# Long convolutions of a Hyena layer on one core: 64 groups written out, a ring of seven Toeplitz tiles filled during the input projection, an eighth of their zeros not loaded

## The chip, the core and the metric

The kernel runs on one core of a Trainium2 chip. The core has a matrix engine (TensorE, PE in the profile, with its weight loads as PEld), a vector engine (VectorE, DVE), a scalar engine (ScalarE, ACT), a general one (GpSimd, POOL), and SyncE (SP), which here only issues DMAs. Each engine runs its own instruction stream and waits for the others by semaphores. Sixteen DMA engines move data between the main memory (HBM) and the on-chip memory SBUF; TensorE writes to another on-chip memory, PSUM. The metric is the device time of one execution in microseconds (us), lower is better.

## The reference, cut to what matters

The kernel computes eight layers one after the other on 32 sequences of 256 steps with 128 channels. The change touches one of them, the fifth, a Hyena layer of order 2:

```python
res = _depthwise_conv3((u @ w_in.T + b_in).transpose(0, 2, 1), conv_w, conv_b)
res = res.reshape(B, ORDER + 1, D, L)            # B = 32, D = 128, L = 256, ORDER = 2
x, v = res[:, :-1], res[:, -1]
h = _hyena_filter(...)                           # ORDER x D x L: one filter per channel and order
for n in range(ORDER):
    y = irfft(rfft(v, 2 * L) * rfft(h[n], 2 * L))[..., :L]   # causal convolution over time
    v = y * x[:, n]
return v.transpose(0, 2, 1) @ w_out.T + b_out
```

## The kernel before

`build` runs a list of layers. Each layer is one or more blocks; at the end of a block all engines meet at a barrier. The Hyena layer (`hyena`, from L1191) has three blocks.

**Input projection** (L1214 to L1279). For each of the 32 sequences VectorE normalises x (L127), TensorE transposes it (L1261), ScalarE copies it to SBUF (L1251), TensorE multiplies it with three shifted weights (L1271), and VectorE adds the bias and writes the result to the SBUF tile `g` (L1236). SP has nothing to do in this block.

**Convolutions** (L1281 to L1381). The 128 channels are cut in groups of four, so there are 32 groups for each order and 64 in all. For one group:
- SP loads a Toeplitz tile (L1306). The filters lie in HBM with 128 zeros ahead of the 256 taps of each channel. Partition p of the tile gets the 256 values that begin p places further on, for four channels: 128 partitions x 4 channels x 256 numbers, 512 KB. The lower partitions begin inside the zeros.
- GpSimd copies the group's four channels of v out of `g` into the tile `vg` (two instructions, L1320).
- TensorE convolves (`convolve`, L1334): eight matrix products of a 128 x 32 piece of `vg` with 256 or 128 columns of the Toeplitz tile, into PSUM. The trace has two records for each of them.
- ScalarE copies PSUM to `conv`, backwards in time within each half (two instructions, L1361).
- TensorE transposes it (`turn`, two instructions, L1343), and VectorE multiplies with x and writes v back to `g` (two instructions, L1378).

All tiles have four places (`RING`), the Toeplitz tile too. The groups run in hardware loops of four groups, and each engine's loop waits at each place for the semaphore of that place. TensorE's order within a loop is convolve(0), convolve(1), turn(0), convolve(2), turn(1), convolve(3), turn(2), turn(3). SP may load place u again when TensorE has convolved the group that was in it, so at most four loads are under way. GpSimd begins the second order only when VectorE has finished the whole first order (L1311 to L1314).

**Output projection** (L1383 to L1444). For each sequence GpSimd copies v, TensorE transposes it (L1416), ScalarE copies it, TensorE multiplies with the output weight (L1425) and adds the bias by a product with a single row (L1426), and VectorE adds it to x (L156) and takes statistics (L151).

Of the kernel before, what the change touches and what calls it, by code (L numbers as in the profile page):

```python
# [19 lines left out]
ACT = mybir.ActivationFunctionType  # L20
# [1170 lines left out]
def hyena(core, filters):  # L1191
# [10 lines left out]
    GR, RING = C // 4, 4  # L1202
    with ExitStack() as ctx:
# [4 lines left out]
        ps = core.psum  # L1208
        zeroed = sem("zeroed")
        normed, xT_ps, xT_sb, p_ps, p_sb = (pair(n) for n in ("normed", "xT_ps", "xT_sb", "p_ps", "p_sb"))  # L1210

        toep_in, v_in, conv_ps, conv_sb, turned, gated = (
            pair(n) + pair(n + "2") for n in ("toep_in", "v_in", "conv_ps", "conv_sb", "turned", "gated"))
        with ExitStack() as ctx2:  # L1214
            block = ctx2.enter_context(nc.Block())

# [7 lines left out]
            def _(dve):  # L1224
# [15 lines left out]
                norm(0, 1)  # L1240
                pipelined(dve, B // 2, step)
# [39 lines left out]
        with ExitStack() as ctx2:  # L1281
            sb2 = lambda n, shape: ctx2.enter_context(nc.sbuf_tensor("hyena_" + n, shape, F32))
            toep = sb2("toep", [P, RING, 4, L])
# [3 lines left out]
            n_k = GR // RING  # L1287
            v_at = 2 * C

            def group(ap4, at):  # L1290

                return ap4[:, :, :, bass.ds(at, 4)].rearrange("p h b j -> p h j b")

            def toeplitz(o, k, u):
                base = filters[o, 0, PAD - P + 1:PAD]
                return bass.AP(filters.tensor, base.offset + (k * 4 * RING + 4 * u) * (PAD + L),
                               [[1, P], [PAD + L, 4], [1, L]])

            @block.sync
            def _(sp):  # L1300
                for o in range(H_ORDER):
                    with sp.Fori(0, n_k) as k:
                        kk = k + o * n_k
                        for u in range(RING):
                            sp.wait_ge(conv_ps[u], done(kk))
                            sp.dma_start(toep[:, u], toeplitz(o, k, u)).then_inc(toep_in[u], 16)  # L1306

            @block.gpsimd
            def _(pool):
                prime(pool, v_in)  # L1310
                for o in range(H_ORDER):  # L1311
                    if o:
                        for u in range(RING):
                            pool.wait_ge(gated[u], done(o * n_k))  # L1314
                    with pool.Fori(0, n_k) as k:
                        kk = k + o * n_k
                        for u in range(RING):
                            pool.wait_ge(conv_ps[u], done(kk))
                            for half in range(2):
                                last = pool.tensor_copy(vg[:, u, half], g[:, half, :, bass.ds(k * 4 * RING + 4 * u + v_at, 4)]  # L1320
                                                        .rearrange("p b j -> p j b"))
                            last.then_inc(v_in[u], 1)

            @block.tensor
            def _(pe):
                prime(pe, conv_ps, turned)
                with pe.Fori(0, H_ORDER * n_k) as k:
                    def convolve(u):
                        pe.wait_ge(toep_in[u], 16 * (k + 1))
                        pe.wait_ge(v_in[u], done(k + 1))  # L1330
                        pe.wait_ge(conv_sb[u], done(k))
                        for half in range(2):
                            for j in range(4):
                                last = pe.matmul(ps[32 * j:32 * j + 32, u, half * P:L], vg[:, u, half, j, :],  # L1334
                                                 toep[:, u, j, 0:L - half * P], start=(half == 0), stop=(half == 1),
                                                 skip_group_check=True)
                        last.then_inc(conv_ps[u], 1)

                    def turn(u):
                        pe.wait_ge(conv_sb[u], done(k + 1))  # L1340
                        pe.wait_ge(gated[u], done(k))
                        for half in range(2):
                            last = pe.transpose(ps[:, RING + u, half * P:(half + 1) * P],  # L1343
                                                conv[:, u, half * P:(half + 1) * P], core.col("ident"))
                        last.then_inc(turned[u], 1)

                    for u in range(RING):
                        convolve(u)
                        if u:
                            turn(u - 1)  # L1350
                    turn(RING - 1)

            @block.scalar
            def _(act):
                prime(act, conv_sb)
                with act.Fori(0, H_ORDER * n_k) as k:
                    for u in range(RING):
                        act.wait_ge(conv_ps[u], done(k + 1))
                        act.wait_ge(turned[u], done(k))
                        for half in range(2):  # L1360
                            last = act.activation(conv[:, u, half * P:(half + 1) * P],  # L1361
                                                  backwards(ps[:, u, half * P:(half + 1) * P]), ACT.Copy)
                        last.then_inc(conv_sb[u], 1)
# [760 lines left out]
```

## Time and profile before

| what | value |
|---|---|
| three runs, median | 2371.2 us |
| lowest and highest | 2371.1 and 2371.37 us |
| the profiled execution | 2375.42 us |
| its span, the time that the profile covers | 2373.6 us |
| mean granted TensorE clock in the span | 0.881 |
| input projection in the span | about 1311 to 1448 us |
| convolutions | about 1448 to 1564 us |
| output projection | about 1565 to 1670 us |

The profile shows one execution. Its rows give busy times of the engines, the granted clock of TensorE as a share of its full speed, and for DMA the share of the 16 engines that is busy (it can come out a little over 1, as packets overlap) and the GB/s that they move. "Idle before, releaser" says how long an engine stood still before a group of instructions and what ended it. The median of the plain runs is 2.4 us under the span and 4.2 us under the profiled execution's own time.

### The profile page before, as it was taken

What the parts mean: (1) busy time and instruction counts of PE and PEld (TensorE: products, weight loads), DVE (VectorE), ACT (ScalarE), POOL (GpSimd) and SP (SyncE); (2) the same over time, 40 slices, a digit from 0 to 9 for tenths busy, and PEclk for the clock granted to TensorE, in tenths of its full rate; (3) what the DMA queues carried; (4) which work ended last, traced back from release to release, by engine and by line L of the source; (5) the groups of instructions that cost most, each with busy time, mean ns of one, the idle gap of its engine ahead of it and who ended that gap; (6) DMA issues with size and microseconds to landing.
All of it is one profiled execution on the core that took longest, in us unless ns stands there. A gap on an engine that the chain in (4) does not pass through costs nothing. (4 is left out here: it accounts for less than half of the span.)

```text
span 2373.6 us, 43359 instructions
## 1 busy us (share of the span) xinstructions
PE 1824.0 (77%) x15377; PEld 1237.1 (52%) x15377; DVE 1514.8 (64%) x3266; ACT 1069.1 (45%) x1931; POOL 140.6 (6%) x232
## 2 busy tenths in 40 slices
PE   2399996666657888566662897789896999999796
PEld 1144443455544665355442554357664667676574
DVE  3555554899976888699995333432572677777675
ACT  0288886545443231354541101211672555555385
POOL 0000000000002333000000002411000000000000
PEclk9999998878878999788885899965895999999998
DMA  4000000000000000000004005920000000000002
GB/s 168 7 2 2 2 2 1 0 0 0 0 1 1 1 1 1 1 0 0 0 0 142 0 0 179 300 87 0 0 0 1 2 2 2 2 2 2 2 0 71
DMA packets 53124, 58.35 MB, mean 25 GB/s; under 512 B 1280, under 2 KB 50688, under 8 KB 52736
## 3 DMA queue, kind: packets, MB, share of 16 engines
q1 hardware_dynamic: 50880, 52.30, 7.1%
q10 hardware_dynamic: 2112, 4.19, 0.5%
q8 instruction: 95, 1.56, 0.3%
q14 instruction: 37, 0.30, 0.0%
HBM read 47.71 MB, written 8.78 MB: 24 GB/s over the span
## 5 line engine op out<-in xcount | busy, mean ns | idle before, releaser
L422 ACT ACTIVATE spike_w<-banks 128x1024 f32<-128x1024 f32 x256 | 244.7, 1025 | 45.5 <-PE banks L457 44.4
L744 PE MATMUL banks<-weights,fp_xq 128*128 128x128 f32 x128 | 35.7, 434 | 190.5 <-DVE fp_xq L550 190.5
L151 DVE BATCH_NORM_STATS2 st<-x (+1 forms) x640 | 140.0, 281 | 33.9 <-DMA x<-scratch 16.6
L1732 DVE TENSOR_REDUCE gqa_nmx<-banks 128x2 f32<-128x256 f32 x128 | 54.3, 424 | 149.3 <-PE banks L1921 149.3
L1812 ACT ACTIVATE gqa_pr<-banks 128x768 f32<-128x768 f32 x128 | 103.7, 810 | 93.4 <-PE banks L1932 88.6
L471 PE MATMUL banks<-spike_w,spike_vp 128*32 128x256 f32 x2048 | 138.1, 388 | 3.1 <-ACT spike_w L422 1.4
L1271 PE MATMUL banks<-taps_w,hyena_xnT 128*128 128x384 f32 x384 | 131.6, 494 | 0.0
L752 PE MATMUL banks<-wguT,fp_xqT 128*128 128x352 f32 x256 | 125.9, 581 | 7.2 <-DVEq L645 3.8
L744 PEld LDWEIGHTS banks<-weights,fp_xq 128*128 128x128 f32 x128 | 22.9, 217 | 198.2 <-DVE fp_xq L550 198.2
L1746 DVE RECIPROCAL gqa_total<-gqa_total 128x128 f32<-128x128 f32 x128 | 119.9, 941 | 7.7 <-ACT gqa_total L1818 7.7
L1531 DVE SCALAR_TENSOR_TENSOR ternary_hl<-banks,ternary_hr 128x512 fp32r<-128x512 f32 x128 | 86.1, 691 | 52.6 <-ACT ternary_hr L1569 52.6
L753 PE MATMUL banks<-wguT,fp_xqT 128*128 128x352 f32 x256 | 112.6, 526 | 0.0
L771 PEld LDWEIGHTS banks<-wdT,fp_hqT 128*128 128x128 f32 (+1 forms) x768 | 100.3, 200 | 19.8 <-ACT fp_hqT L710 7.1
L771 PE MATMUL banks<-wdT,fp_hqT 128*128 128x128 f32 (+1 forms) x768 | 101.7, 284 | 5.5 <-DVE x L651 3.6
L156 DVE TENSOR_TENSOR x<-x,banks 128x256 f32<-128x256 f32 (+1 forms) x96 | 38.6, 402 | 93.3 <-PE banks L1426 76.5
L763 PE MATMUL banks<-weights,fp_hq 128*128 128x128 f32 (+1 forms) x384 | 77.0, 356 | 25.5 <-DVE fp_hq L550 25.3
L1271 PEld LDWEIGHTS banks<-taps_w,hyena_xnT 128*128 128x128 f32 x384 | 71.8, 193 | 44.4 <-issue 2.4
L1569 ACT ACTIVATE ternary_hr<-banks 128x512 fp32r<-128x512 f32 x128 | 76.5, 598 | 35.3 <-PE banks L1609 29.6
L1378 DVE TENSOR_TENSOR hyena_g<-banks,hyena_g 128x128 f32 x128 | 47.3, 431 | 69.0 <-PE banks L1343 69.0
L1236 DVE TENSOR_TENSOR hyena_g<-banks,proj_bias 128x768 f32 (+1 forms) x32 | 30.7, 958 | 88.7 <-PE banks L1271 88.7
L1733 DVE TENSOR_REDUCE gqa_nmx<-banks 128x2 f32<-128x512 f32 x128 | 87.1, 680 | 0.0
L856 DVE TENSOR_TENSOR window_prod<-window_qk 128x768 f32<-128x768 f32 x64 | 75.7, 1222 | 15.3 <-ACT window_v L932 15.3
(260 smaller groups left out, 4531.5 us busy)
## 6 DMA issues: line engine op xcount, KB each, us to landing
hyena_toep<-filters SPq DMA_DIRECT2D x64, 512.0 KB, 5.5
raw_weights<-in_wr SPq DMA_DIRECT2D x1, 4596.0 KB, 13.4
x<-in_x SPq DMA_DIRECT2D x4, 1024.0 KB, 15.3
scratch<-x SPq DMA_DIRECT2D x4, 1024.0 KB, 9.9
out<-x SPq DMA_DIRECT2D x1, 4096.0 KB, 15.9
weights<-in_wf SPq DMA_DIRECT2D x1, 1032.5 KB, 15.5
filters<-filter_h SPq DMA_DIRECT2D x1, 384.0 KB, 2.4
x<-scratch ACTq DMA_DIRECT2D x4, 0.5 KB, 10.6
```

The lines of the kernel that those rows point to most:

```text
L151: dve.bn_stats(self.st[:, k * 2 + u, half, :], self.x[:, k * 2 + u, half, :])
L422: act.activation(w[:, u % RING, 2 * half:2 * half + 2, :, :].rearrange("p g m n -> p (g m n)"), banks_of(u, half).rearrange("p a n -> p (a ...
L471: last = pe.matmul(outs[32 * g:32 * g + 32, :], vp[:, s % 2, mh, UNITS * g + j, :], w[:, u % RING, g, mh, :], start=(j == 0 and mh == 0), ...
L752: pe.matmul(gate[:, half, :], xT_half, core.wguT[:, 0:FFN], start=True, stop=True)
L753: last = pe.matmul(up[:, half, :], xT_half, core.wguT[:, FFN:2 * FFN], start=True, stop=True)
L763: last = pe.transpose(out[0:n], hflat[:, half * FFN + f0:half * FFN + f0 + n], ident)
L771: last = pe.matmul(y[u][:, half * C:(half + 1) * C], hqT[0:n, u, t, half * P:(half + 1) * P], core.wdT[0:n, t, :], start=(t == 0), stop=(t ...
L1271: last = pe.matmul(ps[:, 2 + 2 * u + half, 0:3 * C], xnT[:, u, a:a + P], core.taps_w[:, t, :], start=(t == 0), stop=(t == 2))
L1531: dve.scalar_tensor_tensor(out=hl[:, f, :], in0=hidden[f], scalar=0.0, in1=hr[:, f, :].bitcast(F32), op0=ALU.max, op1=ALU.subtract).then_i ...
L1733: dve.tensor_reduce(nmx[:, n % 2, 1, heads], X2[:, :, P:ROW], AX, ALU.max, negate=True).then_inc(maxed, 1)
L1746: last = dve.reciprocal(total[:, n % 2, cols], total[:, n % 2, cols])
L1812: act.activation(pr[:, n % 2, u], Y2, ACT.Exp).then_inc(expd, 1)
```

## The change

The convolution block is rewritten, and the loads of its Toeplitz tiles begin one block earlier. Cut to its core; the first `@block.sync` and the `memset` stand in the block of the input projection, and of the loops over `groups` the first is SP's, the second GpSimd's, the third TensorE's:

```diff
-    GR, RING = C // 4, 4
+    GR, RING, HELD = C // 4, 4, 7
+    groups = range(H_ORDER * GR)
...
+        toep = sb("toep", [P, HELD, 4, L])
...
+        def load_toeplitz(sp, n):
+            base = filters[n // GR, 0, PAD - P + 1:PAD]
+            at, r = base.offset + 4 * (n % GR) * (PAD + L), n % HELD
+            for low, skip in ((0, P // 2), (P // 2, 0)):
+                sp.dma_start(toep[low:low + P // 2, r, :, skip:],
+                             bass.AP(filters.tensor, at + low + skip, [[1, P // 2], [PAD + L, 4], [1, L - skip]])
+                             ).then_inc(toep_in[r], 16)
...
+            @block.sync
+            def _(sp):
+                for n in groups[:HELD]:
+                    load_toeplitz(sp, n)
...
                 norm(0, 0)
                 norm(0, 1)
+                dve.memset(toep[0:P // 2, :, :, 0:P // 2], 0.0)
                 pipelined(dve, B // 2, step)
...
-                for o in range(H_ORDER):
-                    with sp.Fori(0, n_k) as k:
-                        kk = k + o * n_k
-                        for u in range(RING):
-                            sp.wait_ge(conv_ps[u], done(kk))
-                            sp.dma_start(toep[:, u], toeplitz(o, k, u)).then_inc(toep_in[u], 16)
+                for n in groups[HELD:]:
+                    sp.wait_ge(conv_ps, n + 1 - HELD)
+                    load_toeplitz(sp, n)
...
+                for n in groups:
+                    reach(pool, conv_ps, n + 1 - RING)
+                    reach(pool, gated, n + 1 - GR)
+                    for half, v in enumerate(channels(n, H_ORDER)):
+                        last = pool.tensor_copy(vg[:, n % RING, half], v)
+                    last.then_inc(v_in, 1)
...
+                def convolve(n):
+                    pe.wait_ge(toep_in[n % HELD], 32 * (n // HELD + 1))
...
+                for n in groups:
+                    convolve(n)
+                    if n:
+                        turn(n - 1)
+                turn(groups[-1])
...
-                        for half in range(2):
-                            last = act.activation(conv[:, u, half * P:(half + 1) * P],
-                                                  backwards(ps[:, u, half * P:(half + 1) * P]), ACT.Copy)
+                    act.activation(conv[:, u, :].rearrange("p (h t) -> p h t", h=2),
+                                   ps[:, u, 0:L].rearrange("p (h t) -> p h t", h=2)[:, :, ::-1],
+                                   ACT.Copy).then_inc(conv_sb, 1)
```

In words:
- The Toeplitz tile has seven places and is allocated for the whole layer. The first seven groups are loaded during the input projection.
- Each group is loaded by two DMAs of 64 partitions each. The one for partitions 0 to 63 leaves out their first 64 columns, which are zeros; VectorE sets these columns to zero once. So 448 KB are loaded for a group instead of 512.
- There are no loops in the block any more: the 64 groups are written out for every engine, with one counting semaphore for each kind of step.
- GpSimd may begin the second order's group n when VectorE has finished the first order's group of the same channels.
- ScalarE's copy is one instruction for a group instead of two.

SP's instructions, where the places are the end of the re-layout of x and the beginning of the Hyena layer. Before (ISA, REGISTER_ALU and the branches are the loop's own; each ISA carries a wait):

```order
L1064 DMA scratch<-x 128x8x256 x4
L1052 UNCONDITIONAL_BRANCH
L1299 UNCONDITIONAL_BRANCH
L1302 UNCONDITIONAL_BRANCH
L1302 ISA
L1306 ISA
L1306 DMA hyena_toep<-filters 128x4x256
L1306 ISA
L1306 DMA hyena_toep<-filters 128x4x256
```

Changed, at the same place (`L1226` ends the block of the input projection, `L1310` begins the convolutions):

```order
L1222 DMA hyena_toep<-filters 64x4x192
L1222 DMA hyena_toep<-filters 64x4x256
L1222 DMA hyena_toep<-filters 64x4x192
L1222 DMA hyena_toep<-filters 64x4x256
L1226 UNCONDITIONAL_BRANCH
L1310 UNCONDITIONAL_BRANCH
L1222 DMA hyena_toep<-filters 64x4x192
L1222 DMA hyena_toep<-filters 64x4x256
```

Fourteen of these DMAs now stand ahead of the barrier and 114 behind it; before, all 64 stood behind it.

TensorE's instructions over one round of four groups. Before (L1334 convolves, L1343 transposes):

```order
L1334 MATMUL banks<-hyena_toep,hyena_vg 32x256 x4
L1334 MATMUL banks<-hyena_toep,hyena_vg 32x128 x4
L1343 MATMUL banks<-weights,hyena_conv 128x128 x2
L1334 MATMUL banks<-hyena_toep,hyena_vg 32x256 x4
L1334 MATMUL banks<-hyena_toep,hyena_vg 32x128 x4
L1343 MATMUL banks<-weights,hyena_conv 128x128 x4
L1327 REGISTER_ALU
L1327 COMPARE_AND_BRANCH
```

Changed (L1335 convolves, L1345 transposes):

```order
L1335 MATMUL banks<-hyena_toep,hyena_vg 32x256 x4
L1335 MATMUL banks<-hyena_toep,hyena_vg 32x128 x4
L1345 MATMUL banks<-weights,hyena_conv 128x128 x2
L1335 MATMUL banks<-hyena_toep,hyena_vg 32x256 x4
L1335 MATMUL banks<-hyena_toep,hyena_vg 32x128 x4
L1345 MATMUL banks<-weights,hyena_conv 128x128 x2
```

The two turns at the loop's end have moved apart, so that one turn stands behind each convolution, and the loop's own instructions are gone.

## Rows read from the trace of the kernel before

**Rows 1.** The page's part 2: busy tenths in 40 slices of 59.3 us.
```profile
PEclk9999998878878999788885899965895999999998
DMA  4000000000000000000004005920000000000002
```
**Rows 2.** Windows: input projection, two halves of the convolutions, output projection.
```profile
core 0: us, PE busy (x) PEld busy (x) DVE busy (x) ACT busy (x) POOL busy (x), PEclk, DMA share, GB/s
1310.00:1448.00 138.00, 134.48 (x448) 79.84 (x448) 48.05 (x100) 12.30 (x32) 0.14 (x2) 0.97 0.00 0
1448.00:1506.00 58.00, 41.21 (x574) 20.95 (x574) 22.35 (x60) 13.94 (x63) 23.42 (x64) 0.94 1.00 301
1506.00:1564.00 58.00, 42.71 (x580) 21.71 (x578) 24.79 (x68) 14.57 (x66) 23.41 (x64) 0.94 0.94 279
1564.50:1660.00 95.50, 94.49 (x295) 68.02 (x296) 24.31 (x85) 13.27 (x60) 12.74 (x32) 0.50 0.00 0
```
**Rows 3.** Waits, 1446 to 1566 us: who waited <- for whom, us, times, longest.
```profile
POOL hyena_vg L1320 <- PE banks L1334: 52.8, 49, 3.2
PE banks L1334 <- DMA hyena_toep<-filters: 25.1, 40, 6.2
...
PE banks L1334 <- POOL hyena_vg L1320: 2.1, 1, 2.1
```
**Rows 4.** Timeline at the first loads and the first convolution.
```profile
1448.44 6.68 SPq L1306 DMA_DIRECT2D hyena_toep<-filters  x5
1449.01 2.73 POOL L1320 COPY hyena_vg<-hyena_g 128x128 f32 x8 [137.66 <-PEq L266]
...
1453.01 2.38 PE L1334 MATMUL banks<-hyena_toep,hyena_vg 128*32 128x256 f32 x24 [6.19 <-DMA hyena_toep<-filters]
```
**Rows 5.** Timeline at the end of the convolutions.
```profile
1561.36 0.86 PE L1334 MATMUL banks<-hyena_toep,hyena_vg 128*32 128x256 f32 x16 [0.88 <-DMA hyena_toep<-filters]
...
1562.15 0.44 PE L1343 MATMUL banks<-weights,hyena_conv 128*128 128x128 f32 x2
...
1562.77 1.39 DVE L1378 TENSOR_TENSOR hyena_g<-banks,hyena_g 128x128 f32 x4 [1.37 <-PE banks L1343]
```
**Rows 6.** DMA queues, 1460 to 1500 us: packets, MB, share of 16 engines.
```profile
q1 hardware_dynamic: 12516, 12.43, 102.4%
```
**Rows 7.** The same of 2355 to 2372 us, the store of the result (512 B packets).
```profile
q1 hardware_dynamic: 7760, 3.97, 82.3%
```
**Rows 8.** TensorE's timeline, 1444 to 1462 us and its two clock levels.
```profile
1457.80 0.69 PE L1343 MATMUL banks<-weights,hyena_conv 128*128 128x128 f32 x2
...
1459.30 0.44 PE L1343 MATMUL banks<-weights,hyena_conv 128*128 128x128 f32 x2
1459.94 0.44 PE L1343 MATMUL banks<-weights,hyena_conv 128*128 128x128 f32 x2 [0.21 <-ACT hyena_conv L1361]
```
**Rows 9.** VectorE's timeline at the start of the input projection.
```profile
1313.02 0.60 DVE L127 TENSOR_SCALAR hyena_xn<-x,mean,rstd 128x128 f32<-128x128 f32 x2 [0.27 <-PE banks L1261]
1320.26 0.96 DVE L1236 TENSOR_TENSOR hyena_g<-banks,proj_bias 128x768 f32<-128x768 f32 x1 [6.64 <-PE banks L1271]
```
**Rows 10.** TensorE's timeline at the same place.
```profile
1313.54 6.69 PE L1271 MATMUL banks<-taps_w,hyena_xnT 128*128 128x384 f32 x12
1320.06 0.38 PE L1261 MATMUL banks<-weights,hyena_xn 128*128 128x128 f32 x2
```
**Rows 11.** Instructions of line L1306: ns min/median/max.
```profile
L1306 SPq DMA_DIRECT2D hyena_toep<-filters x64: 372/373/398, 1448.4 to 1556.2; - x64
```
**Rows 12.** DMA queues, 1850 to 2230 us, where TensorE's code is written out too.
```profile
q8 instruction: 41, 0.67, 0.7%
```
**Rows 13.** Window of the same stretch.
```profile
1850.00:2230.00 380.00, 353.29 (x5112) 264.34 (x5113) 272.34 (x522) 196.20 (x342) 0.00 (x0) 1.00 0.01 2
```
**Rows 14.** Window of the kernel's first loads, rows of 8 to 37 KB.
```profile
2.00:12.00 10.00, 0.00 (x0) 0.00 (x0) 0.00 (x0) 0.00 (x0) 0.00 (x0) 1.00 0.89 379
```
**Rows 15.** Window of the last 3.3 us of the convolutions.
```profile
1561.10:1564.40 3.30, 1.66 (x20) 0.81 (x20) 1.68 (x5) 0.45 (x2) 0.00 (x0) 1.00 0.00 0
```

More of the change, by code:

```diff
@@ L1286, in hyena, with channels @@
             block = ctx2.enter_context(nc.Block())
[L1287 to L1297, printed above, removed]
+            def channels(n, part):
+                at = part * C + 4 * (n % GR)
+                return [g[:, half, :, at:at + 4].rearrange("p b j -> p j b") for half in range(2)]
@@ L1308, in _ @@
             @block.gpsimd
             def _(pool):
[L1310 to L1318, printed above, removed]
-                            for half in range(2):
-                                last = pool.tensor_copy(vg[:, u, half], g[:, half, :, bass.ds(k * 4 * RING + 4 * u + v_at, 4)]
-                                                        .rearrange("p b j -> p j b"))
-                            last.then_inc(v_in[u], 1)
+                for n in groups:
[4 more added lines that the diff above has]
+                    last.then_inc(v_in, 1)
@@ L1324, in _ @@
             @block.tensor
             def _(pe):
[L1326 to L1351, printed above, removed]
@@ new lines, in convolve @@
+                def convolve(n):
+                    u = n % RING
+                    pe.wait_ge(toep_in[n % HELD], 32 * (n // HELD + 1))
+                    reach(pe, v_in, n + 1)
+                    reach(pe, conv_sb, n + 1 - RING)
+                    for half in range(2):
+                        for j in range(4):
+                            last = pe.matmul(ps[32 * j:32 * j + 32, u, half * P:L], vg[:, u, half, j, :],
+                                             toep[:, n % HELD, j, 0:L - half * P], start=(half == 0),
+                                             stop=(half == 1), skip_group_check=True)
+                    last.then_inc(conv_ps, 1)
@@ new lines, in turn @@
+                def turn(n):
+                    u = n % RING
+                    reach(pe, conv_sb, n + 1)
+                    reach(pe, gated, n + 1 - RING)
+                    for half in range(2):
+                        last = pe.transpose(ps[:, RING + u, half * P:(half + 1) * P],
+                                            conv[:, u, half * P:(half + 1) * P], core.col("ident"))
+                    last.then_inc(turned, 1)
+                for n in groups:
+                    convolve(n)
+                    if n:
+                        turn(n - 1)
@@ L1353, in _ @@
+                turn(groups[-1])
             @block.scalar
             def _(act):
[L1355 to L1360, printed above, removed]
-                            last = act.activation(conv[:, u, half * P:(half + 1) * P],
-                                                  backwards(ps[:, u, half * P:(half + 1) * P]), ACT.Copy)
-                        last.then_inc(conv_sb[u], 1)
+                for n in groups:
+                    u = n % RING
+                    reach(act, conv_ps, n + 1)
+                    reach(act, turned, n + 1 - RING)
+                    act.activation(conv[:, u, :].rearrange("p (h t) -> p h t", h=2),
+                                   ps[:, u, 0:L].rearrange("p (h t) -> p h t", h=2)[:, :, ::-1],
+                                   ACT.Copy).then_inc(conv_sb, 1)
@@ L1365, in _ @@
             @block.vector
             def _(dve):
[L1367 to L1381 removed]
+                for n in groups:
+                    reach(dve, turned, n + 1)
+                    reach(dve, v_in, n + 1)
+                    y = ps[:, RING + n % RING, 0:L].rearrange("p (h j b) -> p h j b", h=2, j=4)
+                    for half, (v, x) in enumerate(zip(channels(n, H_ORDER), channels(n, n // GR))):
+                        last = dve.tensor_tensor(v, y[:, half], x, ALU.mult)
+                    last.then_inc(gated, 1)
```

19 lines of the change are left out of this document (2 added, 17 removed).

## The prediction

> **What bounds the kernel now.** I read the page's slices first [rows 1]. The layer that changes lies in slices 22 to 28. There the DMA row, which is at zero for most of the kernel, stands at 9 and 2 after the 5, and TensorE's clock falls to 6 and 5 right behind it. The windows put this into stages [rows 2]. The input projection is bound by TensorE: busy 134.48 of 138 us, DMA share 0.00. In the convolutions TensorE is busy 41.21 of 58 us, VectorE and GpSimd about 23, ScalarE 14, and the DMA engines 1.00 and then 0.94. So the convolutions are bound by the loads of the Toeplitz tiles. The output projection is bound by TensorE again (94.49 of 95.5 us) at a clock of 0.50, the lower of its two levels. The waits agree [rows 3]: TensorE's long idle times before a convolution end with a DMA (25.1 us in 40 of them) and one with GpSimd (2.1 us, where the second order begins). GpSimd's 52.8 us are waits for TensorE and cost nothing by themselves.
>
> The rate per group follows from two ends. SP issues the first load at 1448.44 and TensorE can begin at 1453.01, 4.6 us later [rows 4]; the last convolution begins at 1561.36 [rows 5]. One group's own transfer is about 1.7 us of the 4.6, so 2.8 us is the way there and back (issue, first byte, semaphore). (1561.36 - 1448.44 - 2.8) / 64 = 1.72 us for a group of 512 KB.
>
> **The loads after the change.** Packets of 1 KB took 40 x 16 x 1.024 / 12516 = 52.4 ns of an engine [rows 6], packets of 512 B took 17 x 16 x 0.823 / 7760 = 28.8 ns [rows 7]. A packet of 768 B, between them, is taken at 40.6 ns. Half of a group's 512 data packets become that short, so a group's time falls to (52.4 + 40.6) / (2 x 52.4) = 0.887 of 1.72, 1.53 us, and a second semaphore write adds some 0.01: 1.54 us. The ends are 1.73 us (packets cost by number, no gain) and 0.875 x 1.72 = 1.50 us (cost by bytes). I take 1.54, since the packet rows show a fixed part of only some 5 ns.
>
> **The head start.** Seven groups are loaded under the input projection, where the DMA engines do nothing for 138 us [rows 2] and seven groups need 11. TensorE's first convolution then waits for GpSimd's first two copies, not for a DMA: they start at 1449.01 and take 0.7 us [rows 4], so it starts near 1449.9 and ends by 1451.2 even at the lower clock. That frees the first place, group 7 is issued, and from then on 57 loads follow each other. The last lands at 1451.2 + 2.8 + 57 x 1.54 = 1541.8, against 1561.36 before: 19.6 us earlier. With 1.73 it is 8.7 us earlier, with 1.50 21.9. What follows the last landing (a convolution, two turns, VectorE's products, 2.8 us [rows 5]) stays.
>
> **Who is late next.** Written out, TensorE does one convolution and one turn for each group. At the upper clock these take 0.79 us (1561.36 to 1562.15 [rows 5]) and 0.64 us (1459.30 to 1459.94 [rows 8]), together 1.43, under 1.54 but not by much: 1449.9 + 63 x 1.43 = 1540. So TensorE would be ready just before the last tile, and it sets the largest gain, 21 us. GpSimd needs 0.73 and VectorE 0.77 us for a group (busy 46.8 and 47.1 over 64 groups [rows 2]), and ScalarE less with one instruction than with two; all three stay under the loads. The wait at the start of the second order (2.1 us [rows 3]) goes, but the DMA engines mostly worked on through it, so I give it nothing of its own.
>
> **What it adds.** VectorE's memset covers 28 x 64 = 1792 numbers on 64 partitions. A 768-wide instruction took 0.96 us [rows 9], so it takes 2.2 us at most and somewhere near 1 at least. It stands behind the first four normalisations; queued behind it is the normalisation that ended at 1313.6 [rows 9], and who waits for that is TensorE's transpose at 1320.06, behind 6.7 us of products [rows 10]. It costs nothing; without those products it would cost its 2 us. SP's 114 issues in the block take 0.37 us each [rows 11], 0.75 for a group, under 1.54. **Written-out code has to be fetched.** Where TensorE's code is written out later in the kernel, 41 instruction packets of 16 KB came for 5112 products and as many weight loads [rows 12, 13], 125 products for each, and one took 380 x 16 x 0.007 / 41 = 1.0 us of a DMA engine. The 1152 product records of the convolutions are then 9 packets, where the loop had one. Spread over 16 engines that is 0.6 us; if all fall on one engine, that engine is 9 us late and every group waits for its slowest. I take 5.
>
> **Sum.** -19.6 + 5 = -14.6 us, with ends of -21 (TensorE's own pace) and, with no gain from short packets and all fetches on one engine, 0. The profiled span would go from 2373.6 to 2359, the median from 2371.2 to **2356.6 us**. The median stands 2.4 us under the span, and I keep that distance.
>
> **The rival that ends slower: half a tile, half the way in.** Every Toeplitz load before spreads over 128 partitions; now each DMA touches 64. Should the 16 engines then share half as many ways into SBUF, each would get half of what one engine can move at best, which in the kernel's first loads is 379 / 16 / 0.89 = 26.6 GB/s [rows 14]. At 13.3 GB/s a 768 B packet takes 58 ns and a 1 KB one 77, and a group 16 x (58 + 77) = 2.16 us. The last tile lands at 1454.0 + 57 x 2.16 = 1577, 16 us later than before: 2387 us. For it: the engines work through the lower half's DMA and then the upper half's, so they may all be in the same half together. Against it: the loads move 12.43 MB in 40 us, 311 GB/s [rows 6], well under 16 x 26.6, so a way in is not full by itself, seven groups are queued, and nothing forces the engines into step; if they drift, half of them fill one half of the memory while the others fill the other. A half-way result is therefore a rival of its own: 1.85 us, last tile at 1559.5, and with some of the fetches no change, 2371. It decides at (1561.36 - 1454.0) / 57 = 1.88 us for a group: above that the change loses.
>
> The Trainium skill, page SBUF — State Buffer, section "Door 1: The DMA port swizzle", states such a rule: partitions 0 to 63 reach only 8 of 16 ports, a DMA to them was measured at 196 GB/s against 328 for all 128, and under "Can I just issue two DMAs to hit both halves?" that two such DMAs at once gained 6% over one. By that rule's 208 GB/s a group would be an estimated 2.2 us, the same as this rival. No load before has fewer than 128 partitions, so the trace shows it neither way.
>
> **The rival that gains much more: the clock.** Before the output projection TensorE was busy 1.66 of 3.3 us [rows 15], then its clock fell and stayed at 0.50 for the whole stage though it was busy all the time. If the denser convolutions carried the upper level into that stage and it held, a pair of transposes would take 0.44 instead of 0.69 us [rows 8], and the 95.5 us shrink by 0.36, 34 us: about 2322. Against it: the tail of the convolutions is unchanged, and this mix of short products did not raise the clock in 95 us. The page TensorE: Matmul & The Clock Gate of the Trainium skill, in its rules for kernel authors, names idle gaps between bursts as what brings the clock down; the stage here shows that a busy engine can stay down.
>
> **That the change does less than it says:** fetches of code wait behind full DMA queues and TensorE stands still at the block's start or in it. It decides if TensorE loses more than the 14.6 us; 2373 or more.
>
> **Chances.** Forecast 0.44; half way 0.22; shared ways in full 0.25; clock 0.05; starved for code 0.04. The forecast's own range is 2349 to 2372. For 8 in 10 the range leaves out the clock and the upper part of the shared-ways case: **2349 to 2389**. A measurement of this kernel tells about 0.2%, 4.7 us, from no change. Faster by more: 0.40 of the forecast, 0.06 of half way, the clock: 0.51. Within: 0.04 + 0.11 = 0.15. Slower: 0.05 + 0.25 + 0.04 = 0.34.
>
> **What would show it.** Right: the windows of the convolutions give about 1.5 us for a group and a DMA share near 1; TensorE's first convolution starts near 1450 with no DMA wait; its later waits are still for Toeplitz tiles; the input projection keeps its 137 us; about nine more 16 KB instruction packets. Wrong: GB/s in the convolutions falls to near 210 at a share of 1 or more, packets of 1 KB near 77 ns; or waits for TensorE's code; or a clock above 0.50 in the output projection.

## The result and the profile after

The changed kernel takes 2378.6 us (median of 6 runs, 2377.7 to 2384.4) beside 2371.15 us for the kernel before: ratio 1.0039, 95% interval 1.0026 to 1.0052. It is 7.4 us **slower**, where 14.6 us faster was forecast.

| profiled execution, us from the span's start | before | after |
|---|---|---|
| span | 2373.6 | 2382.6 |
| first product of the input projection | 1313.5 | 1309.0 |
| last one ends | 1446.8 | 1441.9 |
| first convolution begins | 1453.0 | 1444.05 |
| VectorE's last gate ends | 1564.2 | 1573.3 |
| first projection product to last gate | 250.6 | 264.3 |
| last gate to the end | 809.4 | 809.3 |

The loss lies between the first convolution and the last gate: 129.3 us after, 111.2 before, 18.1 more. The earlier start gives back 4.1 (6.2 us from the projection's end to the first convolution, now 2.15). The profiled execution of before was 4.2 us over its median and its Hyena layer began 4.5 us later, in layers that the change doesn't touch; that of after was the slowest of its six, 5.8 over its median. In the profiled executions of e1 to e9 below, e4 apart, this layer begins at 1308.3 to 1312.5 us, so the start of 1309.0 is an ordinary one, and the end of the kernel is as long as before. The 5.8 us by which the profiled execution of after is slow must then lie in this layer. An estimate from these numbers: the layer is 13.7 us longer in the two profiles, but 264.3 - 5.8 - 250.6 = 7.9 us longer in an execution near the median. Stages of the layer are compared by their own length.

The slices of the page after, which answer to [rows 1]:

```profile
PEclk9999998888878999788885998875795999999998
DMA  4000000000000000000004207930000000000002
GB/s 167 7 2 2 2 2 1 0 0 0 0 1 1 1 1 1 1 0 0 0 0 150 46 0 150 215 77 0 0 0 1 2 2 2 2 2 2 2 0 71
```

The ring is filled in slice 22, and then come the convolutions with a DMA row of 7, 9 and 3, full like before. But GB/s tells that a full row moves only 215. The windows, which answer to [rows 2] (stretches of the input projection, of the convolutions and of the output projection), say the same (the last three numbers of a line are the granted clock, the DMA share and the GB/s):

```profile
core 0: us, PE busy (x) PEld busy (x) DVE busy (x) ACT busy (x) POOL busy (x), PEclk, DMA share, GB/s
1309.00:1442.00 133.00, 132.87 (x444) 79.13 (x444) 46.03 (x93) 11.94 (x31) 0.00 (x0) 0.98 0.11 23
1448.00:1506.00 58.00, 42.90 (x514) 20.09 (x517) 21.78 (x58) 11.13 (x29) 21.41 (x59) 0.82 1.12 213
1506.00:1564.00 58.00, 40.68 (x504) 19.17 (x496) 20.07 (x54) 10.53 (x28) 19.95 (x55) 0.85 1.13 217
1575.50:1676.00 100.50, 100.46 (x313) 72.29 (x314) 26.16 (x91) 13.73 (x62) 11.61 (x30) 0.50 0.00 0
```

301 and 279 GB/s at shares of 1.00 and 0.94 have become 213 and 217 at 1.12 and 1.13. A group has an eighth fewer bytes and takes longer: 448 KB at 214 GB/s are 2.14 us, against 1.72. Those 2.14 us are of the slow profiled execution; if its 5.8 us are spread over the 57 loads of the stage, an execution near the median has some 2.04 (an estimate). TensorE's granted clock fell with it, from 0.94 to 0.82 and 0.85, in a stage where it waits anyway. The waits of 1446 to 1590 us, beside [rows 3]:

```profile
POOL hyena_vg L1322 <- PE banks L1335: 74.6, 56, 3.0
PEld banks L1335 <- DMA hyena_toep<-filters: 50.8, 56, 2.1
PE banks L1335 <- DMA hyena_toep<-filters: 35.0, 45, 1.9
```

TensorE now waits 35.0 us for Toeplitz tiles where it waited 25.1, and hardly in the first groups. The timeline at the start of the convolutions, beside [rows 4]:

```profile
1444.05 1.55 PE L1335 MATMUL banks<-hyena_toep,hyena_vg 128*32 128x256 f32 x32 [2.16 <-POOL hyena_vg L1322]
1444.96 4.96 SPq L1222 DMA_DIRECT2D hyena_toep<-filters  x6
...
1445.53 0.44 PE L1345 MATMUL banks<-weights,hyena_conv 128*128 128x128 f32 x2
...
1445.90 0.86 PE L1335 MATMUL banks<-hyena_toep,hyena_vg 128*32 128x256 f32 x16
...
1447.06 0.86 PE L1335 MATMUL banks<-hyena_toep,hyena_vg 128*32 128x256 f32 x16
...
1448.21 0.86 PE L1335 MATMUL banks<-hyena_toep,hyena_vg 128*32 128x256 f32 x16
```

The first convolution waits for GpSimd's copies and for no DMA. Then a group takes TensorE 1.15 us (1445.90, 1447.06, 1448.21) while the ring still has tiles. The end, beside [rows 5]:

```profile
1568.92 0.86 PE L1335 MATMUL banks<-hyena_toep,hyena_vg 128*32 128x256 f32 x16 [0.75 <-DMA hyena_toep<-filters]
...
1570.65 0.86 PE L1335 MATMUL banks<-hyena_toep,hyena_vg 128*32 128x256 f32 x16 [0.51 <-DMA hyena_toep<-filters]
...
1571.91 1.39 DVE L1372 TENSOR_TENSOR hyena_g<-banks,hyena_g 128x128 f32<-128x128 f32 x4 [0.99 <-PE banks L1345]
```

The prediction's formula with the measured rate gives this end: the first place is free at 1444.96 when SP issues, and 1444.96 + 2.8 + 57 x 2.14 = 1569.7, where the last convolution begins at 1570.65. The DMA queues of 1460 to 1520 us, with the size and landing of the issues in them:

```profile
q1 hardware_dynamic: 15143, 12.77, 112.2%
...
hyena_toep<-filters SPq DMA_DIRECT2D x28, 256.0 KB, 10.5
hyena_toep<-filters SPq DMA_DIRECT2D x28, 192.0 KB, 9.7
```

A packet takes 60 x 16 x 1.122 / 15143 = 71 ns of an engine on average, the semaphore writes counted as packets too, where the prediction had (52.4 + 40.6) / 2 = 46.5.

### The profile page after: what moved, and what is told of

It reads as the page before. It is cut to its first block and busy times, and to the rows that moved or that the text cites. A ratio compares the mean times of both kernels' runs of the same rounds, so it can differ in the third digit from the quotient of the medians.

```text
span 2382.6 us, 42696 instructions
## 1 busy us (share of the span) xinstructions
PE 1827.5 (77%) x15377; PEld 1235.7 (52%) x15377; DVE 1516.9 (64%) x3267; ACT 1066.4 (45%) x1867; POOL 140.5 (6%) x232
## 5 line engine op out<-in xcount | busy, mean ns | idle before, releaser
L151 DVE BATCH_NORM_STATS2 st<-x (+1 forms) x640 | 140.1, 281 | 34.2 <-DMA x<-scratch 16.9
L1372 DVE TENSOR_TENSOR hyena_g<-banks,hyena_g 128x128 f32<-128x128 f32 x128 | 47.8, 426 | 82.7 <-PE banks L1345 79.5
L1335 PE MATMUL banks<-hyena_toep,hyena_vg 128*32 128x256 f32 (+1 forms) x1024 | 66.2, 386 | 37.4 <-DMA hyena_toep<-filters 35.0
```

What stands on the lines that cost most here:

```text
L151: dve.bn_stats(self.st[:, k * 2 + u, half, :], self.x[:, k * 2 + u, half, :])
```

## Experiments

The theories have the letters that the expectations use. **A**: what costs is that each DMA touches 64 partitions, and so half of the ways into SBUF; with one queue the engines would be in the same half at a time. **B**: the seven places, the written-out code or the earlier start of the loads slow the queue. **C**: the short 768 B packets are slow. **D**: two DMAs for a group are slow. **E**: the rate follows how many loads are under way, against **F**: the loops and waits of the kernel before held its loads back. **G**: a second queue helps whichever partitions it writes. All diffs are cut to their core and are against the changed kernel or an experiment that is named. Each ratio is to runs of the kernel before taken along with that kernel (for e1 to e9 their medians are 2370.5 to 2370.8 us); e2 and e3 have two runs each, the others three to ten. Time for a group is bytes by GB/s of the window 1460 to 1520 us (512 KB, or 448 where zeros are left out; for before the prediction's 1.72 stands); the stage is the profiled execution's, from the projection's first product to the last gate.

| | median, us | ratio to before, 95% | GB/s | us a group | stage, us |
|---|---|---|---|---|---|
| before | 2371.15 | 1 | 300 | 1.72 | 250.6 |
| after | 2378.6 | 1.0039 (1.0026 to 1.0052) | 214 | 2.14 | 264.3 |
| e1 one DMA, full | 2350.7 | 0.9919 (0.9899 to 0.9938) | 348 | 1.51 | 229.7 |
| e2 two halves, full | 2396.8 | 1.0116 (1.0092 to 1.0139) | 220 | 2.38 | 279.1 |
| e3 two DMAs by channels, full | 2350.9 | 0.9922 (0.9900 to 0.9944) | 348 | 1.51 | 229.1 |
| e4 halves on two queues | 2351.7 | 0.9927 (0.9906 to 0.9947) | 317 | 1.45 | 227.8 |
| e5 the same, ring filled by SP | 2346.8 | 0.9904 (0.9887 to 0.9920) | 321 | 1.43 | 227.1 |
| e6 e1 with a ring of four | 2364.1 | 0.9978 (0.9966 to 0.9990) | 318 | 1.65 | 239.3 |
| e7 e1 without the early fill | 2357.4 | 0.9953 (0.9937 to 0.9969) | 348 | 1.51 | 238.5 |
| e8 zeros left out, one wide DMA | 2365.8 | 0.9983 (0.9973 to 0.9993) | 257 | 1.78 | 243.7 |
| e9 two queues, each in both halves | 2369.25 | 0.9996 (0.9982 to 1.0009) | 244 | 1.88 | 251.1 |

**e1, one DMA of all 128 partitions.** The memset goes too, since the DMA writes the zeros.

```diff
-            for low, skip in ((0, P // 2), (P // 2, 0)):
-                sp.dma_start(toep[low:low + P // 2, r, :, skip:],
-                             bass.AP(filters.tensor, at + low + skip, [[1, P // 2], [PAD + L, 4], [1, L - skip]])
-                             ).then_inc(toep_in[r], 16)
+            sp.dma_start(toep[:, r], bass.AP(filters.tensor, at, [[1, P], [PAD + L, 4], [1, L]])
+                         ).then_inc(toep_in[r], 16)
```

> The changed kernel, but each Toeplitz tile is loaded by one DMA of 128 partitions with all 256 columns (512 KB, the memset is gone). Theory A (two DMAs of 64 partitions share half the ways into SBUF, 214 GB/s): the rate returns to about 300 GB/s, packets of 1 KB to about 54 ns, a group to 1.73 us; the last convolution starts about 57 x (2.14 - 1.73) = 23 us earlier than in the changed kernel, time near 2356, faster than the kernel before. Theory B (the seven places, the written-out code or the earlier start of the loads slow the DMA queue): rate stays at 214 GB/s; 14% more bytes at it make the stage 17 us longer, time near 2395.

It is 28 us faster than the changed kernel though it loads a seventh more (512 KB for a group beside 448). Its window and queue of 1460 to 1520 us:

```profile
1460.00:1520.00 60.00, 48.98 (x720) 24.72 (x720) 30.34 (x80) 15.23 (x40) 29.05 (x80) 1.00 1.09 348
```

```profile
q1 hardware_dynamic: 20893, 20.75, 108.5%
```

A packet takes 60 x 16 x 1.085 / 20893 = 50 ns. So all of the loss and more is in how the loads are cut: e1 keeps the seven places, the written-out code and the early start, and theory B is out. It also beat what was expected of it (2356): 348 GB/s is well over the 300 of before, whose share of 1.0 had been read as full engines.

**e2, two halves with all columns.** The memset goes here too, and in e3.

```diff
-            for low, skip in ((0, P // 2), (P // 2, 0)):
+            for low, skip in ((0, 0), (P // 2, 0)):
```

> The changed kernel, two DMAs of 64 partitions each, but both with all 256 columns (512 KB, nothing skipped, the memset is gone). Theory A: every packet of 1 KB takes about 84 ns, a group 32 x 77 ns = 2.46 us, the rate stays at 214 GB/s; 57 x 0.31 = 17 us slower than the changed kernel, near 2396. Theory C (it is the short packets of 768 B, which begin in the middle of a row, that are slow): 1 KB packets return to 54 ns and the time to about 2356.

```profile
1460.00:1520.00 60.00, 41.76 (x464) 18.85 (x456) 18.81 (x51) 9.96 (x26) 18.88 (x52) 0.77 1.13 220
```

```profile
q1 hardware_dynamic: 13659, 13.17, 112.6%
```

All data packets have 1 KB again, as in e1, and one takes 79 ns. The short packets are cleared (theory C): leaving out the zeros is worth 18 us here (2396.8 to 2378.6), and the cut into halves costs 46 (2350.7 to 2396.8).

**e3, two DMAs for a group, each on all partitions.**

```diff
+            for j in (0, 2):
+                sp.dma_start(toep[:, r, j:j + 2, :],
+                             bass.AP(filters.tensor, at + j * (PAD + L), [[1, P], [PAD + L, 2], [1, L]])
+                             ).then_inc(toep_in[r], 16)
```

> The changed kernel, two DMAs for each group as before, but each of 128 partitions and two of the four channels (512 KB in all, the memset is gone): the same number of DMAs, packets and bytes as two halves of 64 partitions with all columns. Theory A: like one DMA, 1.73 to 1.78 us for a group, about 300 GB/s, near 2357. Theory D (two DMAs for a group, with twice the issues and semaphore writes, are slow by themselves): about 214 GB/s as in the changed kernel.

```profile
1460.00:1520.00 60.00, 48.80 (x720) 24.55 (x719) 30.62 (x80) 15.37 (x40) 29.37 (x80) 1.00 1.09 348
```

2350.9 us and 348 GB/s, like one DMA. So neither two DMAs nor their size of 256 KB costs anything: theory D is out. Beside e2, whose DMAs have the same size and packets, what is left is which partitions one DMA touches, and this is what the loss comes from. The Trainium skill, page SBUF — State Buffer, section "Door 1: The DMA port swizzle", puts partitions 0 to 63 at 8 of 16 ports with an asymptote near 218 GB/s. By that rule e2 and the change would sit near that rate, and the runs agree: 220 and 214, against 348.

**e4, the halves on two queues.** SP loads the lower half of every group, ScalarE's queue the upper. Both still leave out the zeros.

```diff
+            low, skip = ((0, P // 2), (P // 2, 0))[part]
...
             @block.sync
             def _(sp):
                 for n in groups[HELD:]:
                     sp.wait_ge(conv_ps, n + 1 - HELD)
-                    load_toeplitz(sp, n)
+                    load_toeplitz(sp, n, 0)
...
+                    if n + HELD < len(groups):
+                        load_toeplitz(act, n + HELD, 1)
```

> The changed kernel with its skipped zeros, but the loads of the upper 64 partitions are issued by ScalarE's queue and those of the lower 64 by SP's, so that both halves are under way at once. Theory A with engines in step (each engine does all of the lower half, then all of the upper half, so one half of the memory's ways always stands idle): both halves together use all ways, the rate rises from 214 towards 290 GB/s, a group to about 1.55 us, near 2350 to 2356. If instead a DMA of 64 partitions is slow by itself whatever runs beside it: 214 GB/s stays, near 2379.

```profile
1460.00:1520.00 60.00, 51.23 (x738) 25.62 (x736) 31.65 (x82) 15.60 (x41) 30.24 (x82) 0.97 1.11 317
```

Two queues bring 317 GB/s with the same two 64-partition DMAs. The whole was no faster than e1, since ScalarE issued its seven loads before its first copy of the projection. Its timeline there:

```profile
1308.01 5.67 ACTq L1222 DMA_DIRECT2D hyena_toep<-filters  x7
...
1314.12 0.66 ACT L1271 ACTIVATE hyena_xnT<-banks 128x256 f32<-128x256 f32 x2 [8.22 <-issue]
...
1314.56 2.29 PE L1291 MATMUL banks<-taps_w,hyena_xnT 128*128 128x384 f32 x3 [4.27 <-ACT hyena_xnT L1271]
```

TensorE stood 4.3 us for it.

**e5, as e4, but SP fills the ring alone.** ScalarE's seven loads ahead of its first copy are gone; in the convolutions it issues the upper halves as in e4.

```diff
                 for n in groups[:HELD]:
-                    load_toeplitz(sp, n)
+                    load_toeplitz(sp, n, 0)
+                    load_toeplitz(sp, n, 1)
```

> As e4_two_queues (upper halves issued by ScalarE, lower by SP, zeros skipped), but the first seven groups are issued by SP alone, both halves. In e4 ScalarE issued seven loads ahead of its first copy, and TensorE's first products began 4.3 us later for it. If that is all, this is 4.3 us faster than e4, near 2347, and the fastest of all by some 3 us over e1; the fill itself runs at 214 GB/s and costs nothing under the input projection. If the fill's slow halves still disturb the first groups, it is like e4.

2346.8 us, the fastest kernel of this study: 24 us under before and 32 under the changed one. Its interval (0.9887 to 0.9920) overlaps that of e1 (0.9899 to 0.9938), so its lead over e1, 4 us by the medians and 2.6 by the stages, is not shown. Window and queues:

```profile
1460.00:1520.00 60.00, 52.22 (x770) 26.34 (x762) 32.47 (x85) 16.27 (x43) 31.38 (x85) 1.00 1.11 321
```

```profile
q10 hardware_dynamic: 11360, 10.95, 61.0%
q1 hardware_dynamic: 11323, 8.19, 48.9%
```

q10 has ScalarE's 1 KB packets, 960 x 0.610 / 11360 = 52 ns each; q1 has SP's of 768 B, 960 x 0.489 / 11323 = 41 ns. These are the prediction's two numbers (52.4 and 40.6).

In these kernels the size of a packet tells its half: 768 B is the lower one, 1 KB the upper. Counted in the traces from 1460 to 1520 us, the half that has fewer packets under way at a moment has 29% of them on average in the changed kernel and 42% in e5. So on one queue the halves do take turns, but the engines don't all turn at once.

**e9, two queues, each going through both halves.** As e5, with the queues dividing a group by channels: each moves the lower half of its two channels and then the upper. The shift of the source by `j` is left out of the diff here.

```diff
-            low, skip = ((0, P // 2), (P // 2, 0))[part]
-            sp.dma_start(toep[low:low + P // 2, r, :, skip:],
...
+            j = 2 * part
+            for low, skip in ((0, P // 2), (P // 2, 0)):
+                sp.dma_start(toep[low:low + P // 2, r, j:j + 2, skip:],
```

> As e5 (ring filled by SP alone, then the loads of a group divided between SP's and ScalarE's queues, zeros not loaded), but the queues divide a group by channels, not by halves: each moves the lower half of its two channels and then the upper half. Two queues and the same packets as in e5, but both queues are in the same half of the partitions at a time, as long as they stay in step. Theory A (half of the ways into SBUF at a time is what costs): while in step about 214 GB/s as in the changed kernel, 2.1 us per group, near 2378 us; if they drift apart, somewhere up to 320 GB/s. Theory G (a second queue is what gives the rate back, whatever halves it writes): 320 GB/s, near 2347 us.

```profile
1445.00:1460.00 15.00, 12.70 (x189) 6.37 (x182) 7.71 (x20) 3.83 (x10) 9.01 (x26) 1.00 0.98 195
1460.00:1520.00 60.00, 40.59 (x559) 19.95 (x558) 23.09 (x63) 12.26 (x32) 22.63 (x63) 0.94 1.13 244
```

The rate in slices of 2.9 us from 1445 us on:

```profile
GB/s 92 238 213 214 212 233 245 244 244 245 240 246 239 247 241 249 244 250 238 244 240 246 246 244 250 244 254 245 250 245 247 251 247 253 247 256 249 247 95 0
```

The second queue by itself gives little. From 1451 to 1459 us the rate is the 213 of the changed kernel, then it rises to some 245 and stays far from 321. Theory G is out as the main cause: of the 107 GB/s between the changed kernel and e5 the second queue accounts for 30 at most, and that each queue keeps to its own half for at least 77. The queues were not in the same half all the time, though. The packet sizes show that q10 changes its half some 0.5 us after q1, in cycles of 2.16 us at first and 1.87 later, so for about half of the time the two queues are in different halves. This is so at 213 GB/s as at 245, and what raised the rate stays open. Each queue also has twice as many DMAs as in e5, of 128 and 96 KB; whether their size costs anything wasn't tried. The Trainium skill, page DMA: Bandwidth & Descriptors, in its rules for kernel authors, says of two transfers to disjoint halves that they serialize, from one issuing engine or from two, and that a spread over engines doesn't help the bandwidth. By that e4 and e5 would have stayed near the changed kernel's 2379. The runs agree for one queue (214) and differ for two (317 and 321 GB/s, 2351.7 and 2346.8 us); the measurement decides.

**e6, e1 with a ring of four.**

```diff
-    GR, RING, HELD = C // 4, 4, 7
+    GR, RING, HELD = C // 4, 4, 4
```

> e1 (one DMA of 128 partitions, all columns) with four places instead of seven, so four groups filled ahead and at most four loads under way. e1 took 1.51 us for a group at 348 GB/s, the kernel before 1.72 at 300 to 313. Theory E (the rate follows the number of loads under way): 1.70 us for a group; with three groups fewer ahead about 60 x 0.19 + 3 x 1.5 = 16 us slower than e1, near 2367. Theory F (the loops and waits of the kernel before held the loads back): stays at 1.51, only 4.5 us slower, near 2355.

```profile
1460.00:1520.00 60.00, 44.78 (x662) 22.50 (x658) 27.64 (x74) 14.22 (x37) 27.21 (x74) 1.00 1.04 318
```

```profile
q1 hardware_dynamic: 19111, 18.98, 103.4%
```

13.4 us slower than e1 by the medians and 9.6 by the stages, against 16 by theory E and 4.5 by F. The times lie between the two; the rate decides for E. The same stretch ahead of the second order, in the kernel before and here:

```profile
1460.00:1500.00 40.00, 29.77 (x433) 15.39 (x434) 17.93 (x49) 10.69 (x48) 17.82 (x49) 1.00 1.02 311
1460.00:1500.00 40.00, 29.73 (x441) 15.00 (x434) 18.16 (x48) 9.25 (x25) 17.66 (x48) 1.00 1.04 317
```

With loops 311 GB/s and written out 317, both with four places, so the loops (F) held back very little. With four loads under way the engines move 318 GB/s and with seven 348, so the share of 1.04 here, and of 1.00 in before, wasn't the most that they can do. A load takes 5.7 us from issue to landing here and 8.8 in e1.

**e7, e1 without the early fill.** The block that loads seven groups under the projection is gone, and SP issues all 64 in the convolutions.

```diff
-                for n in groups[:HELD]:
-                    load_toeplitz(sp, n)
...
-                for n in groups[HELD:]:
-                    sp.wait_ge(conv_ps, n + 1 - HELD)
+                for n in groups:
+                    reach(sp, conv_ps, n + 1 - HELD)
```

> e1 with its seven places, but the first seven groups are loaded at the start of the convolutions, not under the input projection. This is the price of the head start: TensorE waits some 4.5 us for the first tile, and 7 x 1.5 us of transfers come on top, less what TensorE's own pace hides: 12 to 13 us slower than e1, near 2363.

6.7 us slower than e1 by the medians and 8.8 by the stages, not the 12 to 13 that were expected. The rate is the same 348. In its timeline the first convolution waits for a DMA again:

```profile
1444.37 6.20 SPq L1221 DMA_DIRECT2D hyena_toep<-filters  x7
...
1448.53 1.51 PE L1327 MATMUL banks<-hyena_toep,hyena_vg 128*32 128x256 f32 x16 [5.43 <-DMA hyena_toep<-filters]
```

The early fill saves less than seven loads of 1.51 us, and the starts show why: e7 issues its first load right at 1444.37, e1 can issue its eighth only when a convolution has freed a place, at 1445.46, so e1 leads by its seven groups less that second. Counted from the projection's first product (1310.1 in e7, 1309.3 in e1) the loads start 134.3 and 136.2 us in, and 7 x 1.51 - 1.9 = 8.7, against 8.8 in the stages.

**e8, zeros left out on one queue with a wide DMA.** Columns 64 to 255 come in one DMA on all 128 partitions, columns 0 to 63 of the upper half in another.

```diff
-            for low, skip in ((0, P // 2), (P // 2, 0)):
-                sp.dma_start(toep[low:low + P // 2, r, :, skip:],
-                             bass.AP(filters.tensor, at + low + skip, [[1, P // 2], [PAD + L, 4], [1, L - skip]])
+            for low, skip, width in ((0, P // 2, L - P // 2), (P // 2, 0, P // 2)):
+                sp.dma_start(toep[low:P, r, :, skip:skip + width],
+                             bass.AP(filters.tensor, at + low + skip, [[1, P - low], [PAD + L, 4], [1, width]])
```

> The same 448 KB as the changed kernel, cut another way: one DMA of all 128 partitions for columns 64 to 255 (768 B packets) and one of the upper 64 partitions for columns 0 to 63 (256 B packets). Theory A: only the small second DMA meets the shared ways; 32 x 44 ns + 16 x about 20 to 30 ns = 1.7 to 1.9 us for a group, near 2360 to 2370, between e1 and the changed kernel. If any DMA of 64 partitions in the stream halves the rate: 214 GB/s again, near 2379.

```profile
q1 hardware_dynamic: 26723, 15.35, 113.2%
```

257 GB/s and 2365.8 us, as expected: better than the changed kernel by 13 us, but 15 worse than e1, which loads every zero. It has 768 packets for the 448 KB of a group where e1 has 512 for 512 KB. In the traces a 768 B packet takes 52 ns here, as much as e1's of 1 KB (51), and one of 256 B takes 21. So the shorter rows saved nothing and the added packets came on top. Whether the 768 B packets are slow for their shape or for the 64-partition DMAs between them wasn't tried.

## Why the prediction was wrong

**The step that failed is "The loads after the change"**: a group's time was scaled from 1.72 us by the length of packets to 1.54, with ends of 1.50 and 1.73. It took 2.14. The scaling came out in e5 (52 and 41 ns), where each half has a queue of its own, but not on one queue with the halves in turn: there a 1 KB packet takes 79 ns (e2) instead of 50 (e1). The bounds left this out, because the rows nearest to it all had DMAs over 128 partitions. Each of the 57 loads cost 0.60 us more than forecast, 34.2 us in all, and -19.6 + 34.2 = 14.6 is close to the 13.7 by which this layer is longer in the two profiles. In the medians the forecast missed by 22 us, 7.4 against -14.6.

That DMAs of 64 partitions in turn on one queue cost this is shown by e2 beside e3, and e4 and e5 show that on two queues most of the rate comes back (317 and 321 GB/s, against 348 with whole DMAs). Why is argued: that most engines are in one half at a time fits, but 29% of the packets are in the other half at an unchanged 214 GB/s, and the trace doesn't tell which engine moved a packet. This last step is not shown.

**The rival that ends slower was the right one** in kind, and near in size: 2.16 us a group against 2.14 in the profile and an estimated 2.04 near the median. Its 77 ns for a 1 KB packet stand beside 79 in e2, at a share of 1.13, or beside 2.38 us / 32 = 74 ns by e2's time of a group. It was given 0.25. Its "against" fell in both parts. "A way in is not full by itself" was read from 311 GB/s at a share of 1.02, but that rate was set by the depth of four (e6). And "nothing forces the engines into step; if they drift, half of them fill one half" came true in part, as the 29% show, but didn't help: from 1448 to 1564 us the rate stays at 213 to 217 GB/s. Its time, 2387 us, was 8.4 too high. The first place was free 1.7 us earlier than forecast (1444.96 in a profile whose layer begins 4.5 us earlier, so 1449.5 beside 1451.2), and 57 x (2.16 - 2.04) = 6.8 us more are the groups of an execution near the median. The break-even of 1.88 us a group is borne out: e9 has just that and is level with before (0.9982 to 1.0009).

**The head start was right in kind.** Seven groups landed under the projection, no DMA wait at the first convolution, the place freed 0.9 us after its start (1.3 forecast). GpSimd's copies wait ended 2.15 us after the projection, 3.1 forecast. e7 prices the whole fill at 6.7 us, with e1's rate.

**Who is late next: wrong size.** TensorE's pace was put at 0.79 + 0.64 = 1.43 us for a group; it is 1.15, as the turn adds 0.37 (1445.53 to 1445.90 in the trace) and the 0.64 held a wait of 0.21 and 0.06 by which the next product begins before the turn has ended. The limit of the gain was therefore deeper than 21 us, and e5 passed it.

**What the kernel before was bound by: half right.** It was bound by its loads, but by how many were under way, not by what the engines can move. From before to e1 the stage loses 20.9 us with the same bytes and packets: 11.3 are there with four places (e6, with the early fill and the written-out order), 9.6 come with the other three, which are also three more groups filled ahead. By the medians the two parts are 6.7 and 13.4 us. The forecast had no term for depth. It also gave nothing for the wait where the second order begins: in the kernel before the engines moved 250 GB/s at a share of 0.87 from 1508 to 1514 us, about 1 us lost, and e6 kept 322 GB/s from 1500 to 1540. Of the change as made this gain was lost to the halves.

**What it adds: right where it could be seen.** The memset took 1.55 us (0.96 to 2.2 forecast) and hid behind the first products, with the projection at 133 us as before. The instruction line, tile and median below show SP's issues at 0.90 us instead of 0.37, so 1.80 for a group's two where 0.75 were forecast, still under the 2.14 of a group:

```profile
L1222 SPq DMA_DIRECT2D hyena_toep<-filters x128: 573/902/1752, 1306.7 to 1561.2; - x128
...
L1258 DVE MEMSET hyena_toep<- x1: 1552/1552/1552, 1308.5 to 1308.5; 64x1792 f32 x1
```

For code there are nine more 16 KB packets, as forecast (the page has 104; before had 95). The 5 us taken for them stay open: e1, written out in the same way, holds 1.51 us a group with them, and by the formula its last convolution would begin at 1445.46 + 2.8 + 57 x 1.51 = 1534.3 where the trace has 1536.4. So they can't be much, but no run had the loads without them. The rival of TensorE starved for code didn't show.

**The clock: right to leave out.** The output projection stayed at 0.50 in the changed kernel, and also behind e1's convolutions, which had run at 1.00 and where TensorE then stood 2.0 us between its last turn and the first product of the output projection. This window of e1 is from that stage, which is at 0.50 from its first products on:

```profile
1575.50:1639.00 63.50, 63.50 (x199) 45.78 (x199) 16.86 (x60) 8.92 (x40) 7.20 (x18) 0.50 0.00 0
```

The range, 2349 to 2389, held the time, since it reached to this rival; the sign and the centre were wrong. The chances erred too: the rival's time of a group was worked out to between 1 and 6% of what happened, and the rule of the Trainium skill, page SBUF — State Buffer, section "Door 1: The DMA port swizzle", stood beside it, while all that spoke against it was read from loads of another shape.

## What to carry to other kernels

When a load is cut by partitions, price it as a new kind of transfer, not as the old one with shorter packets; here leaving out an eighth of the bytes gained 18 us, and the cut into halves that it needed cost 46. Keep 128 partitions in a DMA, or send the two halves from two queues at once, and count the instructions that the second issuer then stands in front of. A DMA share near 1 doesn't prove that the engines are at their limit: add places to the ring before cutting bytes. Shorter rows need a measurement of their own: over all 128 partitions, in e8, they saved nothing.

## What was not expected of the hardware

- A busy share of 1.00 to 1.04 with four loads of 512 KB under way is 300 to 318 GB/s; with seven it is 1.09 and 348. The same engines at 1.12 to 1.13 moved only 214 and 220 with DMAs of 64 partitions. The share tells neither the rate nor the distance from the limit.
- One queue with alternating halves keeps 213 to 217 GB/s for all its groups, though 29% of its packets are in the other half; two queues, one for each half, give 317 to 321 GB/s; two queues that each go through both halves begin at 213 and settle near 245.
- SP's time to issue a load grows with the loads under way: with one DMA a group the median is 360 ns with four places (e6, first line) and 1412 with seven (e1, second line), where it hides beside the group's 1.51 us of loading. A DMA of 64 partitions also takes longer to issue: 573 ns at least in the changed kernel and e2, against 359 in e3 with as many bytes as e2:

```profile
L1221 SPq DMA_DIRECT2D hyena_toep<-filters x64: 359/360/609, 1310.2 to 1544.2; - x64
L1221 SPq DMA_DIRECT2D hyena_toep<-filters x64: 359/1412/2169, 1307.0 to 1527.3; - x64
```
